# Two cross-attention layers: order of projections and transposes in the first, grouping of value products in the second, row scaling on another engine

**Trace summary.** One profiled execution on the slowest core, in us unless ns is written; L12 is line 12 of the kernel. 1 busy time (PEld: TensorE's weight loads), 2 busy tenths in 40 slices (PEclk: granted clock), 3 DMA queues, 4 the chain that ended last, 5 costly groups with the idle time before them and its releaser, 6 DMA issues. The chain is left out here.

```text
span 2604.0 us, 35555 instructions
## 1 busy us (share of the span) xinstructions
PE 2356.7 (91%) x13184; PEld 1504.8 (58%) x13184; DVE 1743.8 (67%) x3158; ACT 1137.0 (44%) x1806; POOL 930.6 (36%) x533
## 2 busy tenths in 40 slices
PE   5999999999999869799999999999999957989897
PEld 3555655655655557565556556655665535656565
DVE  6998798799788567555554555455445328878784
ACT  3555455455455310144453455344445513544454
POOL 3422221222122100157565666566656721100010
PEclk9999999999999978899999999999999977888887
DMA  3000000100000021310000000000000010000000
GB/s 109 19 1 25 17 1 4 38 1 1 1 17 1 10 59 45 103 45 1 1 25 17 1 1 25 17 1 1 1 17 1 1 60 9 1 1 25 17 1 25
DMA packets 62630, 48.59 MB, mean 19 GB/s; under 512 B 12226, under 2 KB 61954, under 8 KB 62466
## 3 DMA queue, kind: packets, MB, share of 16 engines
q1 hardware_dynamic: 62468, 46.40, 5.8%
HBM read 38.01 MB, written 8.39 MB: 18 GB/s over the span
## 5 line engine op out<-in xcount | busy, mean ns | idle before, releaser
L439 POOL TENSOR_TENSOR cross_acc_pool<-cross_acc_pool,cross_probs 128x1024 f32<-128x1024 f32 x192 | 456.9, 2380 | 55.7 <-ACT cross_probs L532 35.1
L654 DVE TENSOR_REDUCE cross_part<-cross_ring 128x1 f32<-128x512 f32 x512 | 323.9, 683 | 141.0 <-PE cross_ring L793 141.0
L425 POOL TENSOR_TENSOR latent_KR<-latent_rot 128x256 f32<-128x256 f32 x128 | 175.8, 1373 | 606.7 <-DVE latent_rot L648 606.7
L532 ACT ACTIVATE cross_probs<-cross_scores 128x1024 f32<-128x1024 f32 x256 | 249.6, 1024 | 105.0 <-PE cross_scores L826 101.0
L532 ACT ACTIVATE latent_probs<-latent_scores 128x1024 f32<-128x1024 f32 x256 | 247.5, 1019 | 86.7 <-PE latent_scores L822 86.7
L683 DVE TENSOR_TENSOR latent_acc_dve<-latent_acc_dve,latent_probs 128x1024 f32<-128x1024 f32 x192 | 257.9, 1343 | 10.0
L842 PE MATMUL cross_outT<-cross_probs,cross_VN 128*64 128x512 f32 x1024 | 255.0, 620 | 0.0
L842 PE MATMUL latent_outT<-latent_probs,latent_VN 128*64 128x512 f32 x1024 | 247.9, 605 | 0.7 <-DVE latent_probs L669 0.7
L669 DVE TENSOR_SCALAR latent_probs<-latent_probs 128x1024 f32<-128x1024 f32 x256 | 167.5, 693 | 9.4 <-ACT latent_probs L532 9.3
L793 PE MATMUL cross_ring<-cross_KH,cross_QH 64*128 64x512 f32 x512 | 141.5, 476 | 31.3 <-DVE cross_part L654 21.2
L439 POOL TENSOR_TENSOR cross_acc_pool<-cross_probs 128x1024 f32<-128x1024 f32 x32 | 76.8, 2400 | 246.6 <-PE cross_ring L854 220.6
(11 more groups left out here) (294 smaller groups left out, 5532.6 us busy)
## 6 DMA issues: line engine op xcount, KB each, us to landing
latent_C<-in_ctx_dram SPq DMA_DIRECT2D x4, 1024.0 KB, 6.5
cross_C<-in_ctx_dram SPq DMA_DIRECT2D x4, 1024.0 KB, 6.9
latent_XN<-in_x_dram SPq DMA_DIRECT2D x4, 512.0 KB, 3.9
latent_WRAW<-in_L_xattn_Wkv_dram SPq DMA_DIRECT2D x16, 128.0 KB, 2.5
latent_X<-in_x_dram SPq DMA_DIRECT2D x4, 512.0 KB, 3.8
x_after<-latent_X SPq DMA_DIRECT2D x4, 512.0 KB, 2.9
experts_raw<-in_L_ffn_expert_w_dram SPq DMA_DIRECT2D x1, 2048.0 KB
experts_XN<-x_after SPq DMA_DIRECT2D x4, 512.0 KB, 3.9
```

What stands on the lines that cost most here:

```text
L425: nc.gpsimd.tensor_tensor(KR[:, 2 * t:2 * t + 2, :], rot1s[n % 2][:, :, :], rot2s[n % 2][:, :, :], ALU.add)\
L439: nc.gpsimd.tensor_tensor(acc_pool[:, :, :], first[:, :, :], probs[g % PROBS][:, :, :], ALU.add)\
L532: nc.scalar.activation(probs[g % PROBS][:, :, :], scores[g % 2][:, :, :], ACT.Exp, scale=SCALE)\
L654: nc.vector.reduce_max(part[:, qt, h, i:i + 1], bank[:, :], AX.X).then_inc(taken, 1)
```

**Timings so far.**

| what | value |
|---|---|
| time, median of 3 runs (lowest, highest) | 2608.24 us (2607.88, 2609.44) |
| profiled execution: own time, span | 2605.82 us, 2604.0 us |
| mean granted TensorE clock, share of full | 0.939 |
| first attention, 325 to 520 us: busy TensorE / VectorE / ScalarE / GpSimd, clock | 188.19 / 167.06 / 98.53 / 45.88 us of 195, 1.00 |
| second attention, 1240 to 1435 us: the same | 189.22 / 95.94 / 87.64 / 117.35 us of 195, 0.98 |
| first scores, first attention | 40.9 us |
| value products, second attention | from 1135.1 to 2084 us |
| one row-maximum reduction on VectorE (L654) | 683 ns |
| one clip on VectorE (L669) | 693 ns, 256 of them |

**Computes.**

```python
# first context attention (latent); 16 heads of 64
lat = layer_norm(layernorm(x)); ctx = layer_norm(context)
q = lat @ Wq; k, v = split(ctx @ Wkv); k = apply_rope(k, cos, sin)
attn = softmax(clip(q @ k.T * scale, -11.0, 11.0))
x = x + (attn @ v) @ Wo + bo
...
# second context attention (cross); 16 heads of 64
q = layernorm(x) @ Wq + bq; k = context @ Wk + bk; v = context @ Wv + bv
x = x + (softmax(q @ k.T / 8) @ v) @ Wo + bo
```

**Patch.** In the plan of the first attention, the fourth projection of a step moves into the step before, the others move up by a part, and both groups of key transposes move from ahead of a pair of value products to behind one. Its clips are made for two tiles in one instruction. In the second attention the value products of four key tiles stand together at the head of every even part, and the `probs` ring has six buffers in place of four. In both layers the scaling of normalised rows goes from VectorE to ScalarE, as scale and shift, with one more small VectorE instruction for the shift and a semaphore of its own. The diff, cut to its core:

```diff
@@ context_plan, per step
-        if latent:
-            put(tail, s, 0, ("kv", s, 3))
-            put(mid, s, 1, ("kT", s, 1))
-        if s > 0 and latent:
-            put(tail, s, 0, ("sum", s - 1))
+        if latent and s > 0:
             put(late, s, 0, ("norm", s - 1))
...
+            before_sum, behind_sum = [], []
             if entering:
                 n = b + 1
-                tail[s * parts] = [("kv", s, 3), turn(n, "c", 0), ("sum", s - 1), turn(n, "c", 1)]
+                before_sum, behind_sum = [turn(n, "c", 0)], [turn(n, "c", 1)]
                 put(tail, s, 1, turn(n, "x", 0), ("kv", s + 1, 0), turn(n, "x", 1))
                 put(tail, s, 2, turn(n, "c", 0, 1), ("kv", s + 1, 1), turn(n, "c", 1, 1), ("q", s + 1))
+                put(tail, s, 3, ("kT", s + 1, 0), ("kv", s + 1, 2), ("kv", s + 1, 3))
             elif more:
-                put(tail, s, 1, ("kv", s + 1, 0))
-                put(tail, s, 2, ("kv", s + 1, 1), ("q", s + 1))
-            if more:
-                put(mid, s, 3, ("kT", s + 1, 0))
-                put(tail, s, 3, ("kv", s + 1, 2))
+                before_sum = [("kv", s + 1, 0)]
+                put(tail, s, 1, ("kv", s + 1, 1), ("q", s + 1))
+                put(tail, s, 2, ("kT", s + 1, 0), ("kv", s + 1, 2))
+                put(tail, s, 3, ("kv", s + 1, 3))
+            put(tail, s, 0, ("kT", s, 1), *before_sum, *[("sum", s - 1)] * (s > 0), *behind_sum)
             continue
@@ context_plan, the list
-        plan += [("q", 0)] + [("kv", 0, t) for t in range(2)] + [("kT", 0, 0), ("kv", 0, 2)]
+        plan += [("q", 0)] + [("kv", 0, t) for t in range(2)] + [("kT", 0, 0), ("kv", 0, 2), ("kv", 0, 3)]
...
-        behind = [("AV", *divmod(s * KT + 2 * d - 2 + i, KT)) for i in range(2)] if n else []
+        if latent:
+            behind = [("AV", *divmod(s * KT + 2 * d - 2 + i, KT)) for i in range(2)] if n else []
+        else:
+            behind = [("AV", *divmod(s * KT + 2 * d - 4 + i, KT)) for i in range(4)] if n and d % 2 == 0 else []
...
-        if d == 0 and not latent:
+        if d % 2 == 0 and not latent:
             plan += behind + front[n] + scores + mid[n]
         else:
             plan += front[n] + scores + mid[n] + behind
         plan += clips + tail[n] + adds + late[n]
@@ context_layer
-    PROBS = 4 if latent else 4
+    PROBS = 4 if latent else 6
...
-        probs = [sb(f"probs{i}", [P, 2, NQ]) for i in range(PROBS)]
+        all_probs = sb("probs", [P, PROBS, 2, NQ])
+        probs = [all_probs[:, i, :, :] for i in range(PROBS)]
@@ scalar
+                elif kind == "rows":
+                    _, b, of, k, j = item
+                    rows = XN if of == "x" else C
+                    act.wait_ge(norm_steps, norm_steps_after["newton", b, of, k])
+                    for i in range(j, j + 2):
+                        last = nc.scalar.activation(rows[:, i, :], rows[:, i, :], ACT.Identity, scale=newton[3][:, i:i + 1],
+                                                    bias=shifts[:, i:i + 1])
+                    last.then_inc(rows_ready, 1)
@@ vector
-                elif kind == "rows":
-                    _, b, of, k, j = item
-                    rows = XN if of == "x" else C
-                    for i in range(2):
-                        nc.vector.tensor_scalar(rows[:, j + i, :], rows[:, j + i, :], mv[:, j + i, 0:1], newton[3][:, j + i:j + i + 1],
-                                                ALU.subtract, ALU.mult).then_inc(norm_steps, 1)
+                    nc.vector.scalar_tensor_tensor(out=shifts[:, 0:n], in0=mv[:, 0:n, 0], scalar=-1.0, in1=newton[3][:, 0:n],
+                                                   op0=ALU.mult, op1=ALU.mult).then_inc(norm_steps, 1)
...
-                elif kind == "clip":
+                elif kind == "clip" and item[2] % 2 == 1:
...
-                    tile = probs[g % PROBS]
+                    both = all_probs[:, (g - 1) % PROBS:g % PROBS + 1, :, :].rearrange("p t h n -> p (t h n)")
                     dve.wait_ge(exp_done, g + 1)
-                    nc.vector.tensor_scalar(tile[:, :, :], tile[:, :, :], exp(CLIP), exp(-CLIP), ALU.min, ALU.max)\
-                      .then_inc(clipped, 1)
+                    nc.vector.tensor_scalar(both, both, exp(CLIP), exp(-CLIP), ALU.min, ALU.max).then_inc(clipped, 2)
@@ tensor
-                        pe.wait_ge(norm_steps, norm_steps_after["rows", b, of, int(latent and of == "x"), n - 2])
+                        pe.wait_ge(rows_ready, rows_before["rows", b, of, int(latent and of == "x"), n - 2] + 1)
...
                         what, cols = slice(1, 3), slice(p * P, (p + 1) * P)
+                        pe.wait_ge(w_split, p + 1)
```

More of the change, by code:

```diff
@@ L200, in context_plan @@
     last = steps - 1
-    plan += [("AV", last, KT - 2), ("AV", last, KT - 1), ("evac", last), ("sum", last), ("norm", last)]
+    plan += [("AV", last, t) for t in range(KT - (2 if latent else 4), KT)] + [("evac", last), ("sum", last), ("norm", last)]
     plan += [("out", B - 1, t) for t in range(QT)] + [("store", B - 1)]
@@ L235, in context_layer @@
     rounds = {item: n + 1 for n, item in enumerate(i for i in plan if i[0] == "aggr")}
-    norm_steps_after, n = {}, 0
+    norm_steps_after, rows_before, n, done = {}, {}, 0, 0
     for item in plan:
-        if item[0] in ("stat", "aggr", "newton", "rows"):
+        if item[0] in ("stat", "aggr", "newton"):
             rows = QT if item[2] == "x" else KT
-            n += {"stat": 2, "aggr": rows, "newton": 4, "rows": 2}[item[0]]
+            n += {"stat": 2, "aggr": rows, "newton": 5}[item[0]]
             norm_steps_after[item] = n
+        rows_before[item] = done
+        done += item[0] == "rows"
     last_turn = [max(unit[i] for i in plan if i[:2] == ("turn", b)) for b in range(B)]
@@ L267, in context_layer @@
         varr, rstd, carrier = sb("varr", [P, KT]), sb("rstd", [P, KT]), sb("carrier", [P, 1])
-        newton = [sb(f"newton{i}", [P, KT]) for i in range(4)]
+        newton, shifts = [sb(f"newton{i}", [P, KT]) for i in range(4)], sb("shifts", [P, KT])
         if latent:
@@ L290, in context_layer @@
         norm_steps, var_ready, rsqrt_ready = sem("norm_steps"), sem("var_ready"), sem("rsqrt_ready")
+        rows_ready = sem("rows_ready")
         w_high, w_split = sem("w_high"), sem("w_split")
@@ L571, in _ @@
                         dve.wait_ge(norm_steps, base)
+                        dve.wait_ge(rows_ready, rows_before[item])
                     for i in range(2):
@@ L585, in _ @@
                     n = QT if of == "x" else KT
-                    base = norm_steps_after[item] - 4
+                    base = norm_steps_after[item] - 5
                     dve.wait_ge(rsqrt_ready, rounds["aggr", b, of, k])
```

**Predicted.** The prediction took TensorE to bound both context attentions. Its terms, -24 + 6 - 7 - 5 + 3 = -27 us, taken as -26, gave 2582 us, range 2562 to 2602.

**Effect.** Run time went down by 0.88%.

The changed kernel takes 2586.81 us (median of three runs, 2581.18 to 2588.91) against 2608.24 us before: a ratio of 0.9912, 95% interval 0.9887 to 0.9937, or 21.4 us less.

| stretch | before, us | after, us | difference |
|---|---|---|---|
| start to first scores of the first attention | 40.9 | 48.1 | +7.2 |
| first attention, first to last scores | 837.1 | 799.4 | -37.7 |
| up to the first scores of the second attention (experts in between) | 250.8 | 250.3 | -0.5 |
| second attention, first to last scores | 951.2 | 962.1 | +10.9 |
| from there to the end | 524.0 | 527.0 | +3.0 |

A forecast was written before the change was run, and what follows sets the result against it.

The forecast's parts named there:

- the first one's waits for the rotated keys: First attention: key transposes wait 31.0 us for GpSimd's sum; 22 to 26 us of it would go, counted as -24.
- the first attention's sum: First attention: -24 us, all from shorter waits for the rotated keys; paired clips counted nothing.
- Pairing the clips buys nothing by itself: First attention: pairing clips saves VectorE instructions that nothing waits for, so no gain.
- The start of the first layer would be 5 us later, that of the second 1 us: Layer starts: normalisation rows on ScalarE come ahead of weight slices and copies, costing about 6 us.
- The second attention would gain 9 us: Second attention: -7 for fewer changes of kind, -5 for a later sum, +3 for more waiting.
- 7 from fewer changes of kind: Second attention: groups of four save two changes between kinds per step, 0.11 us each, 7 us in 32 steps.
- 5 from a later sum: Second attention: a step's sum comes one pair later, taking about half of its 10.5 us wait for GpSimd.
- The term for more waiting: Second attention: odd parts lose the value products as cover for the row maxima; 3 us more waiting allowed.
- The case that the forecast gave for a slower kernel: Second attention: maxima hold TensorE two reductions at each odd part, 87 us, about 2665 us in all; slower 0.09.
- moved VectorE work counts where TensorE waits for it: Both attentions: VectorE work shortened or moved counts only where TensorE waits for it; no size given.
- Half of the 10.5 us that the sums wait for GpSimd would go: Second attention: the sum of a step comes one more pair later, counted as -5 us.

**Why the forecast time was met although one of its steps failed.**

The forecast was 2582 us, the measured time 2586.81 us. The direction and size came out, but the size by luck, from errors of opposite sign: the first attention gained 37.7 us where 24 were forecast, and the second lost 10.9 where a gain of 9 was forecast.

The main cause of the measured outcome is the new order of projections and key transposes in the first attention. With that order alone undone, the kernel took 2619.23 us, 32.4 us more than the changed kernel's 2586.81 and more than the 2608.24 us before the change. Against it stands the grouping of value products in the second attention: with pairs put back alone, the kernel took 2546.04 us, so the groups gave back 40.8 us. That kernel's second attention took 921.2 us, 30.0 less than before the change; most of this, by the trace, comes from the row scalings that left VectorE, which the forecast put at nothing there.

Point by point:

- *TensorE sets the pace of both attentions, and the first one's waits for the rotated keys (its transposes need sums that GpSimd makes) would shrink by 22 to 26 us.* Right. They fell from 31.0 to 6.7 us. With the transposes back ahead of the value products but the projections early, the first attention took 808.6 us, with the whole old order 833.8 us: the longer cover is worth 25.2 us, 23.6 of them such waits.
- *Left out of the first attention's sum: the transposes now stand beside projections, products of the same kind.* The forecast counted changes of kind (of the tile of the array that a product uses) in the second attention only. With the transposes put back between scores and value products, and 0.8 us of waits for keys left, the first attention took 808.6 against 799.4 us. TensorE was busy 11.9 us longer, 0.19 us for each of 64 groups of transposes, and idle 2.7 us less. The Trainium skill, "TensorEngine Tiling (Array Packing)", section "Key Properties", says that changing the tiling mode drains TensorE; the trace agrees, with 0.59 us from the start of the transposes to products of 128x64 tiles and 0.41 us to products of the full array.
- *Pairing the clips buys nothing by itself.* Compatible: with the old order, paired clips and moved rows together left the first attention at 833.8 against 837.1 us. In the changed kernel value products waited 4.0 us for clips, where it had been 0.7 us. The clips were not tried alone.
- *The start of the first layer would be 5 us later, that of the second 1 us.* The first came 7.2 us later; the second took 50.4 us from the experts' last store to its first scores, where it had been 49.9. Putting the rows back on VectorE gave back 3.0 of the 7.2 us, and the old order 1.7 us (first scores at 46.4 us), since a fourth projection now stands ahead of the first scores. The remaining 2.5 us were not parted; with the same start of the layer, the first scores came at 47.3 to 48.1 us.
- *The second attention would gain 9 us: 7 from fewer changes of kind, 5 from a later sum, less 3 for more waiting.* This is the step that failed; the stretch grew by 10.9 us, from 951.2 to 962.1. The term for more waiting was mis-sized: 3 us against 39.4, as TensorE's waits ahead of one small product rose from 2.2 to 41.6 us, and the lower granted clock behind four of these waits cost 10.0 us more. The forecast looked at the maxima themselves and at the banks they hold; what lost its cover was the end of their chain. Four reductions on VectorE, their top and its negation must be through before TensorE's small product that spreads the negated maxima (the shift), and that now stands ahead of the four value products that would hide them. Moving the shift between those value products removed as much as undoing the groups: 2546.80 us. The case that the forecast gave for a slower kernel named a right place, the parts of a step that lost their value products, but the wrong waiter, the products of the maxima, and priced it at 87 us.
- *Also left out of that sum: the rows moved off VectorE.* In the kernel before, five waits of 3.3 us behind pairs of slow row scalings make up 16.7 of the 21.0 us that TensorE waited for maxima in the second attention, and the value products behind these five took 7.3 us longer than at the full clock: 24.0 of the 30.0 us by which the second attention is shorter with the pairs back, an estimate from one profiled execution. The forecast said itself that moved VectorE work counts where TensorE waits for it; here it did. With the rows back on VectorE, and all else as changed, waits for maxima rose from 1.5 to 12.6 us, the second attention by 10.7 us, the first by 5.6 us and the whole time by 11.0 us.
- *Half of the 10.5 us that the sums wait for GpSimd would go.* 1.8 us went, and not by a later sum. The 10.5 us were two waits, one of 7.8 us behind the last step, where nothing stands ahead of the sum, and one of 2.7 us within the attention. With the groups kept and the shift moved, the latter was 2.7 us again, so the grouping did not shorten it.
- *7 us from fewer changes of kind in the second attention.* Not parted: moving the shift between value products adds as many changes as the groups take away, and in the changed kernel the lower granted clock lies over the busy time.

Whether six buffers in place of four matter was not tried; with them and pairs the second attention took 921.2 us.

**What to carry to other kernels.**

When work is regrouped on the engine that sets the pace, list every product that waits for another engine's chain and check what stands between the chain's start and that product afterwards; here one small product, ahead of the cover instead of within it, cost 40 of the 61 us that the change is worth with that product moved (2608.24 - 2546.80). The wait need not fall on the instructions that start the chain. And time an instruction where it is to run: a row scaling that is cheap alone may be slow, and hold up what stands behind it, beside another engine's long instructions.

**What the runs showed of the hardware.**

VectorE's scaling of a row of 128x256 took three times as long in the second attention, where GpSimd adds for most of the time (620 of 951 us), as in the first (215 of 837 us). These are VectorE's groups in the kernel before (busy us, mean ns of one, idle us before):

```profile
L661 DVE TENSOR_SCALAR cross_negtop<-cross_top 128x512 fp32r<-128x512 f32 x32 | 33.9, 1059 | 1.1
L601 DVE TENSOR_SCALAR cross_XN<-cross_XN,cross_mv,cross_newton 128x256 f32<-128x256 f32 x16 | 21.8, 1410 | 0.0
L601 DVE TENSOR_SCALAR latent_XN<-latent_XN,latent_mv,latent_newton 128x256 f32<-128x256 f32 x32 | 13.4, 463 | 0.1
...
L1286 DVE TENSOR_SCALAR self_negtop<-self_part 128x512 fp32r<-128x512 f32 x16 | 6.8, 427 | 2.2
```

The negation of the maxima shows it too: 427 ns in the self-attention, 1059 ns here, and 1488 ns after the change, which lengthened the chain that TensorE waits for; the reductions, from PSUM, stayed at 683 and 685 ns. That it goes with GpSimd, and not with the stage, is seen within the kernel before: of the 32 negations for the second attention, four fell where GpSimd ran nothing and took 0.43 us each; the other 28 ran beside its instructions and took 0.53 to 2.50 us. The Trainium skill, "SBUF — State Buffer", section "Who interferes with whom", says that a scaling of this sort on VectorE can run in a mode that takes a port pair shared with GpSimd, and that whichever engine issues first holds it for its whole instruction; the trace agrees, with 1410 against 463 ns.

The second surprise is the clock that TensorE was granted after its longer waits. These are stretches of the kernel after around a wait of 2.19 us that ended at 1178.04, and one of 1.43 us that ended at 1210.04 (columns as above, the clock third from the end):

```profile
1170.00:1175.50 5.50, 5.40 (x33) 3.85 (x31) 3.18 (x6) 3.24 (x4) 5.21 (x4) 1.00 0.00 0
1178.00:1181.00 3.00, 2.96 (x10) 1.64 (x12) 0.60 (x1) 0.60 (x1) 2.15 (x1) 0.50 0.00 0
1181.50:1186.00 4.50, 4.50 (x18) 1.48 (x16) 0.09 (x1) 0.50 (x1) 0.00 (x0) 0.65 0.00 0
1196.00:1201.00 5.00, 5.00 (x34) 2.45 (x30) 1.89 (x3) 0.92 (x1) 4.86 (x3) 1.00 0.01 3
1210.00:1215.00 5.00, 4.96 (x28) 2.26 (x30) 0.88 (x2) 1.20 (x2) 2.16 (x1) 1.00 0.00 0
```

Behind the longer wait the clock was 0.50, the 1.2 GHz level, and the timeline shows what that cost:

```profile
1178.04 1.08 PE L810 MATMUL cross_ring<-cross_identr,cross_negtop 128*128 128x128 f32 x4 [2.19 <-issue]
1179.06 6.39 PE L852 MATMUL cross_outT<-cross_probs,cross_VN 128*64 128x512 f32 x16
```

The 16 value products took 6.39 us; behind the wait of 1.43 us they took 3.65. Four waits of the shift, of 2.19 to 2.33 us, were followed so: the products behind them took 6.39, 5.35, 6.45 and 6.40 us, together 10.0 us more than four times 3.65. A fifth, of 2.37 us, was not: 3.65 us. In the kernel before, each of the five waits of 3.3 us for maxima was followed by the same level (0.50), and the pair of value products behind it took 3.19 to 3.68 us in place of 1.94. With pairs put back, or with the shift moved, one wait above 2 us is left in the second attention (2.7 us, for GpSimd's sum), and the mean clock there was 1.00. So a wait's price can be more than its length.
